# Attention 1: scores computed twice, once as rows for the maxima and once turned for the exponentials

### Which function is being tuned?

```python
def _L1_xattn_ref(x, context, Wq, Wk, Wv, Wo, bo):   # x (32, 56, 128), context (32, 1500, 96)
    HEADS, DIM_HEAD = 16, 64
    SCALE = DIM_HEAD ** (-0.5)
    q = (x @ Wq).reshape(B, N, HEADS, DIM_HEAD).transpose(0, 2, 1, 3)
    k = (context @ Wk).reshape(B, M, HEADS, DIM_HEAD).transpose(0, 2, 1, 3)
    v = (context @ Wv).reshape(B, M, HEADS, DIM_HEAD).transpose(0, 2, 1, 3)
    dots = jnp.einsum('bhnd,bhmd->bhnm', q, k) * SCALE
    attn = jax.nn.softmax(dots, axis=-1)
    out = jnp.einsum('bhnm,bhmd->bhnd', attn, v)
    return out.transpose(0, 2, 1, 3).reshape(B, N, HEADS * DIM_HEAD) @ Wo + bo
```

### What was edited?

The function `attend_heads` is written anew. A context is now 24 slots: 12 tiles of 125 keys for each half of the rows (448 rows, `hr`). The maxima are taken from a single score product of the high parts for each unit and bank (21 of 500 columns for a context, one context ahead). Their negatives, split in two, are turned by one transpose and put, masked by unit, into 16 more rows of the queries; the keys have ones in these rows, so that the turned scores come out with the shift added. The turned scores (keys on partitions, three products of 448 columns a slot) go through two exponentials, one written as fp32r, one as fp32, and their difference is the low part, taken by VectorE in even slots and by GpSimd in odd ones. The transposes of probabilities, the division of 1500 columns a unit, and the copies out of PSUM are gone. The values have a column of ones, so that row 96 of the sums is the denominator; it goes by a small transfer to 112 partitions, through a reciprocal, to a tensor in device memory and back to 96 partitions, and GpSimd multiplies the sums by it. The loops stay unrolled. The call passes the new tensor `dens` (64 x 448).

```diff
+    units, slots, lag, deep, R = width // P, 2 * KT, 4, 3, 6
+    rows, hr = BANKS * units, width // 2
...
+        def sequences(step):
+            for n in range(-1, B):
+                for j in range(slots):
+                    step(n, j)
+            for j in range(18):
+                step(B, j)
+        def row_products(n, j):
+            return range(min(rows, rows * j // 18), min(rows, rows * (j + 1) // 18)) if n + 1 < B else ()
...
+            def quotients(h):                                  # sync engine
+                s = h % 2
+                sp.wait_ge(o_kept, h + 1)
+                sp.dma_start(den[:, s, :], o_sb[C:CO, s, :]).then_inc(den_in, 16)
+                sp.wait_ge(inverted, h + 1)
+                sp.dma_start(dens[h, :].rearrange("(p f) -> p f", f=4), inv[:, s, :]).then_inc(inv_out, 16)
+                sp.wait_ge(inv_out, 16 * (h + 1))
...
+                sp.dma_start(rec[:, s, :], dens[h:h + 1, :].broadcast_to([C, hr])).then_inc(rec_in, 16)
...
+            def normalise(h):                                  # GpSimd, at steps 13 and 1
+                pool.tensor_tensor(on_t[i % 2][:, n % 2, h % 2 * hr:(h % 2 + 1) * hr], o_sb[0:C, h % 2, :], rec[:, h % 2, :],
+                                   ALU.mult).then_inc(normed, 1)
+            def low_part(v):                                   # GpSimd: odd slots; VectorE has the same for even ones
+                pool.wait_ge(exped, 2 * v + 2)
...
+                pool.tensor_tensor(p_lo[:, v % R, :], prob[:, v % 4, :], p_hi[:, v % R, :].bitcast(F32), ALU.subtract
+                                   ).then_inc(low_odd, 1)
...
-                    for n, (part, w) in enumerate(((qhi, 0), (qhi, 1), (qlo, 0))):
-                        m = pe.matmul(ps_s[:, k, 0:BK], part[:, b, h, rows], cxt[:, h, w, keys], start=(n == 0),
-                                      stop=(n == 2))
+                if v >= BANKS:
+                    pe.wait_ge(maxed, v - BANKS + 1)
+                pe.matmul(ps_s[:, k, 0:BK], qhi[0:C, i % 2, s, u * P:(u + 1) * P],
+                          cxt[0:C, n % deep, 0, k * BK:(k + 1) * BK], start=True, stop=True).then_inc(scored, 1)
...
+            def turned_scores(n, j):
+                if j == 0:
+                    pe.wait_ge(shifted, n + 1)
+                if v >= 3:
+                    pe.wait_ge(exped, 2 * (v - 2))
+                out = turned_at[v % 3][0:NK, 0:hr]
+                pe.matmul(out, cxt[0:C + 16, r, 0, keys], qhi[0:C + 16, i % 2, s, at], start=True, stop=False)
+                pe.matmul(out, cxt[0:C, r, 0, keys], qlo[:, i % 2, s, at], start=False, stop=False)
+                pe.matmul(out, cxt[0:C, r, 1, keys], qhi[0:C, i % 2, s, at], start=False, stop=True).then_inc(turned, 1)
+            def sums(v):
+                if t == 0 and h > 0:
+                    pe.wait_ge(o_kept, h)
+                pe.wait_ge(low_odd if v % 2 else low_even, v // 2 + 1)
+                pe.matmul(ps_o[0:CO, 0:hr], cn_hi[:, b, t, :], p_hi[:, v % R, :], start=(t == 0), stop=False)
+                pe.matmul(ps_o[0:C, 0:hr], cn_lo[:, b, t, :], p_hi[:, v % R, :], start=False, stop=False)
+                pe.matmul(ps_o[0:CO, 0:hr], cn_hi[:, b, t, :], p_lo[:, v % R, :], start=False, stop=(t == KT - 1)
+                          ).then_inc(summed, 1)
...
+            def step(n, j):                                    # TensorE
+                v = slots * n + j
+                if live(v):
+                    turned_scores(n, j)
+                for x in row_products(n, j):
+                    row_scores(n + 1, x)
+                if live(v - lag):
+                    sums(v - lag)
+                if projects(n, j, 16):
+                    project(n // 2 - 1)
+                q = asks_of(n, j)
+                if q is not None:
+                    queries(n // 2 + 1, q)
+                if j == 20 and n + 1 < B:
+                    shifts(n + 1)
...
+                act.activation(p_hi[:, v % R, :], src, ACT.Exp).then_inc(exped, 1)       # ScalarE, each slot
+                act.activation(prob[:, v % 4, :], src, ACT.Exp).then_inc(exped, 1)
```

More of the change, by code:

```diff
@@ L972, in _, with attend_heads @@
             pairs(act, half)
[L975 to L992, removed]
+def attend_heads(nc, g, name, ctx_d, ctx_t, dens, ob, a_w, vo):
+    heads, hq, nq, width = HEADS, TC // PAIR, HEADS // (TC // PAIR), HEADS * L
+    units, slots, lag, deep, R = width // P, 2 * KT, 4, 3, 6
+    rows, hr = BANKS * units, width // 2
+    total = slots * B
+    asks = (5, 7, 9, 11)
+    dp = hr // 4
@@ L993, in attend_heads @@
     with ExitStack() as ctx:
         st = Stage(nc, ctx, name + "m")
[L995 to L1001, removed]
+        cxt = st.sb("cxt", [C + 16, deep, 2, S], F32R)
@@ new lines, in attend_heads @@
+        raw = st.sb("raw", [NK, KT * C])
+        cn_hi, cn_lo = st.sb("cn_hi", [NK, 2, KT, CO], F32R), st.sb("cn_lo", [NK, 2, KT, C], F32R)
+        qhi, qlo = st.sb("qhi", [C + 16, 2, 2, width], F32R), st.sb("qlo", [C, 2, 2, width], F32R)
+        prob = st.sb("prob", [NK, 4, hr])
+        p_hi, p_lo = (st.sb(n, [NK, R, hr], F32R) for n in ("p_hi", "p_lo"))
+        bank_max, neg_max = st.sb("bank_max", [P, 2, units, BANKS]), st.sb("neg_max", [P, units])
+        shift, at_unit = st.sb("shift", [P, 16], F32R), st.sb("at_unit", [16, units])
@@ L1002, in attend_heads @@
+        o_sb, rec = st.sb("o_sb", [CO, 2, hr]), st.sb("rec", [C, 2, hr])
+        den, inv = st.sb("den", [dp, 2, 4]), st.sb("inv", [dp, 2, 4])
         on_t = [st.sb("on_t", [C, 2, width]), g.xn[0:C, :, :].rearrange("p t d -> p (t d)").rearrange(
@@ L1004, in attend_heads @@
         ps_s = st.ps("ps_s", [P, BANKS, 512])
-        ps_t = [st.ps(f"ps_t{n}", [P, 512]) for n in range(BANKS)]
+        turned_at = [st.ps(f"turned_at{n}", [P, 512]) for n in range(3)]
         ps_o, ps_q = st.ps("ps_o", [P, 512]), st.ps("ps_q", [P, 512])
[L1007 to L1012, removed]
+        keys_in = [st.sem(f"keys_in{h}") for h in range(deep)]
@@ new lines, in attend_heads @@
+        (prepared, vals_in, keys_high, keys_low, vals_high, vals_low, scored, maxed, combined, max_high, max_split,
+         shift_made, shifted, turned, exped, low_even, low_odd, summed, o_kept, den_in, inverted, inv_out, rec_in, normed, q_made, q_high,
+         q_kept, projected, out_kept) = (st.sem(x) for x in (
+             "prepared", "vals_in", "keys_high", "keys_low", "vals_high", "vals_low", "scored", "maxed", "combined",
+             "max_high", "max_split", "shift_made", "shifted", "turned", "exped", "low_even", "low_odd", "summed",
+             "o_kept", "den_in", "inverted", "inv_out", "rec_in", "normed", "q_made", "q_high", "q_kept", "projected", "out_kept"))
@@ L1013, in attend_heads @@
         ctx_v = ctx_d.rearrange("b (p t) c -> p b (t c)", t=KT)
+        prepared_all = 5
         block = ctx.enter_context(nc.Block())
[L1016 to L1028, removed]
@@ L1048, in load_vals @@
             def load_vals(n):
[L1049 to L1053, removed]
-            load_vals(0)
[L1055 to L1064, removed]
@@ L1065, in _ @@
-            for b in range(2):
-                sp.wait_ge(keys_in[b], 16 * NP)
-            sp.wait_ge(vals_in, 32 * 2 * NP)
+                for part in SPLIT:
+                    sp.dma_start(raw[part, :], ctx_v[part, n, :]).then_inc(vals_in, 16)
+            def quotients(h):
[5 more added lines that the diff above has]
+                sp.wait_ge(inv_out, 16 * (h + 1))
+                if h >= 2:
+                    sp.wait_ge(normed, h - 1)
+                sp.dma_start(rec[:, s, :], dens[h:h + 1, :].broadcast_to([C, hr])).then_inc(rec_in, 16)
@@ new lines, in _ @@
+            load_keys(0)
+            load_vals(0)
+            load_keys(1)
+            load_keys(2)
+            for n in range(-1, B + 1):
+                if n >= 1:
+                    quotients(2 * n - 1)
+                if n + 2 < B:
+                    sp.wait_ge(vals_low, BANKS * (n + 2))
+                    load_vals(n + 2)
+                if 0 <= n < B:
+                    quotients(2 * n)
+                    if n + 3 < B:
+                        sp.wait_ge(turned, slots * (n + 1))
+                        load_keys(n + 3)
@@ L1069, in _ @@
+            for r in range(deep):
+                sp.wait_ge(keys_in[r], 16 * len(range(r, B, deep)))
+            sp.wait_ge(vals_in, 32 * B)
+            sp.wait_ge(rec_in, 32 * B)
         @block.gpsimd
         def _(pool):
[L1071 to L1077, removed]
@@ L1093, in divide @@
[L1093 to L1112, removed]
@@ L1114, in _, with keys_hi @@
[L1114 to L1118, removed]
+            def keys_hi(n, c):
+                at = slice(c * BK, (c + 1) * BK)
+                pool.wait_ge(keys_in[n % deep], 16 * (n // deep + 1))
+                pool.tensor_tensor(cxt[0:C, n % deep, 0, at], cxt[0:C, n % deep, 1, at].bitcast(F32),
```

(221 more changed lines are left out.)

143 lines of the change are left out of this document (72 added, 71 removed).

### What does the profiler show before the change?

The page is one execution under the profiler, slowest core; times in us unless marked ns, Lnnn a source line. Parts: engine busy times, 40 slices in busy tenths (PEclk is TensorE's granted clock), DMA queues, the critical chain, the costliest instruction groups (busy, mean ns, idle before and its releaser), DMA issues. The chain is left out here.

```text
span 4447.2 us, 83400 instructions
## 1 busy us (share of the span) xinstructions
PE 3863.2 (87%) x30821; PEld 3216.6 (72%) x30821; DVE 3315.1 (75%) x6324; ACT 2488.7 (56%) x5601; POOL 2077.4 (47%) x2160
## 2 busy tenths in 40 slices
PE   6799999985799999999999867778699999985883
PEld 5577777764799999999999855556477777764752
DVE  1688888866577777777777688898688888875656
ACT  4366666652466666666666556666366666663431
POOL 0223222221577777777777566677223222322500
PEclk7799999996899999999999988899699999996996
DMA  9454554530101001000010100000345445534092
GB/s 342 109 115 105 116 120 106 112 82 8 31 22 32 27 27 32 27 27 27 27 32 27 27 22 20 20 1 1 90 112 121 112 106 121 118 70 113 1 205 55
DMA packets 102313, 318.67 MB, mean 72 GB/s; under 512 B 35494, under 2 KB 44376, under 8 KB 101912
## 3 DMA queue, kind: packets, MB, share of 16 engines
q1 hardware_dynamic: 98328, 294.91, 28.1%
q10 hardware_dynamic: 3584, 18.43, 1.1%
HBM read 146.27 MB, written 19.54 MB: 37 GB/s over the span
## 5 line engine op out<-in xcount | busy, mean ns | idle before, releaser
L1099 POOL TENSOR_TENSOR a1m_prob<-a1m_prob,a1m_den 128x500 f32<-128x500 f32 x672 | 666.2, 1018 | 303.5 <-DVE a1m_den L1253 303.5
L1279 ACT ACTIVATE a1m_prob<-a1m_ps_s,a1m_neg_max 128x500 f32<-128x500 f32 x672 | 446.9, 674 | 486.1 <-DVE a1m_neg_max L1232 486.1
L1229 DVE TENSOR_REDUCE a1m_bank_max<-a1m_ps_s 128x1 f32<-128x500 f32 x672 | 451.9, 678 | 231.6 <-PE a1m_ps_s L1147 231.2
L809 DVE TENSOR_REDUCE a2m_bank_max<-a2m_ps_s 112x1 f32<-112x500 f32 x768 | 481.3, 669 | 86.0 <-PE a2m_ps_s L679 83.7
L809 DVE TENSOR_REDUCE a0m_bank_max<-a0m_ps_s 112x1 f32<-112x500 f32 x768 | 481.6, 669 | 85.3 <-PE a0m_ps_s L679 82.1
L1180 PE MATMUL a1m_ps_o<-a1m_prob_t,a1m_cn 125*96 125x256 f32 (+1 forms) x3456 | 502.8, 299 | 0.4 <-DVE a1m_prob_t L1241 0.4
L1180 PEld LDWEIGHTS a1m_ps_o<-a1m_prob_t,a1m_cn 125*96 125x96 f32 x3456 | 467.5, 161 | 33.2 <-issue 0.6
L1147 PE MATMUL a1m_ps_s<-a1m_cxt,a1m_qhi 96*128 96x500 f32 x1344 | 435.0, 405 | 3.2 <-ACT a1m_prob L1279 1.8
L910 ACT ACTIVATE a0m_prob_t<-a0m_ring 125x448 f32<-125x448 f32 x768 | 382.1, 548 | 94.7 <-PE a0m_ring L633 93.5
L910 ACT ACTIVATE a2m_prob_t<-a2m_ring 125x448 f32<-125x448 f32 x768 | 382.1, 549 | 89.5 <-PE a2m_ring L633 88.3
L1241 DVE TENSOR_TENSOR a1m_prob_t<-a1m_ps_t,a1m_prob_t 125x512 fp32r<-125x512 f32 x672 | 420.2, 680 | 1.5 <-ACT a1m_prob_t L1290 1.4
(11 more groups left out here) (748 smaller groups left out, 8469.9 us busy)
## 6 DMA issues: line engine op xcount, KB each, us to landing
a0m_ks<-a0m_k_hi SPq DMA_DIRECT2D x256, 187.5 KB
a2m_ks<-a2m_k_hi SPq DMA_DIRECT2D x256, 187.5 KB
a0m_ks<-a0m_k_lo SPq DMA_DIRECT2D x128, 187.5 KB
a2m_ks<-a2m_k_lo SPq DMA_DIRECT2D x128, 187.5 KB
ctx_t<-pro_tr ACTq DMA_DIRECT2D x32, 562.5 KB
a0m_raw<-ctx_t SPq DMA_DIRECT2D x32, 562.5 KB
a1m_cxt<-ctx_t SPq DMA_DIRECT2D x32, 562.5 KB
a2m_raw<-ctx_t SPq DMA_DIRECT2D x32, 562.5 KB
```

The source lines that it names most:

```text
L809: dve.tensor_reduce(bank_max[:, h % 2, u, c:c + 1], ps_s[0:ur, c, 0:BK], AX.X, ALU.max).then_inc(maxed, 1)
L1099: pool.tensor_tensor(prob[:, s, at], prob[:, s, at], den[:, s:s + 1].broadcast_to([P, BK]), ALU.mult).then_inc(divided, 1)
L1229: dve.tensor_reduce(bank_max[:, s, k:k + 1], ps_s[:, k, 0:BK], AX.X, ALU.max).then_inc(bank_maxed, 1)
L1279: act.activation(prob[:, s, k * BK:(k + 1) * BK], ps_s[:, k, 0:BK], ACT.Exp, bias=neg_max[:, s:s + 1], accum_out=bank_den[:, s, k:k + 1]). ...
```

### How fast was the old version?

| | |
|---|---|
| median of three runs | 4450.69 us |
| profiled execution, its own time / its span | 4448.94 us / 4447.2 us |
| busy over the whole span | PE 87%, VectorE 75%, ScalarE 56%, GpSimd 47% |
| score products of this stage (L1147) | first start at 1165.2 us, last at 2522.8 us |
| that is, for each of the 32 contexts | 42.4 us |
| this stage's products and transposes in PE records, for each context | 63 scores, 84 transposes, 108 sums, 16 queries, 16 projections |

### What was predicted before the run?

TensorE was taken as the bound: 42.4 to 38.6 us a context saves 122 us over 32 (160 at 0.20 a product); against 14, some 10 and 19 us of costs, 80 to 120 gained: 4355 us, range 4305 to 4430.

### Faster or slower?

Run time went down by 2.7%.

The changed kernel takes 4326.51 us (median of four runs, 4324.75 to 4331.86) against 4450.94 us before: 124.4 us less, a ratio of 0.9729 with a 95% interval of 0.971 to 0.9748. The profiled execution took 4326.5 us with a span of 4324.7 us.

What follows compares the result with a forecast made beforehand.

Steps and rivals of the forecast that it cites:

- TensorE's work per context: Attention on PE: 144 products of 448 columns, 21 row products and 3.7 us take 38.6 us a context, before 42.4.
- Its 0.208: Price in us of one product of 448 columns on PE, estimated between 256 and 500 columns; 144 make 30.0 us.
- The lower 0.20: Alternative price in us of one 448-column product on PE; with it the gain over 32 contexts would be 160 us.
- Its 3.7: PE time in us per context for queries and projections, the remainder of the old context, said to stay.
- The exposed first maxima: Stage start: the first context's 21 reductions at 0.678 us, exposed ahead of its turned scores, cost 14 us.
- The last quotient's three transfers: End of the stage: the last quotient's three transfers cost some 10 us.
- The waits at 64 half contexts: Sums wait for their single PSUM bank to be copied, perhaps 0.3 us at each half context, 19 us.
- The other engines stay under TensorE: Per context ScalarE takes 29 us, VectorE about 26 and GpSimd about 29, all under PE.
- The slower rival: Late low parts or exponentials hold PE: 768 slots at 1.85 us, not 1.6, kernel near 4540 us; chance of slower 0.09.

### Why was the prediction right?

The forecast was 4355 us in a range of 4305 to 4430, and 4326.5 was measured. The main cause is the one it named: TensorE bounds this attention, and the rewriting gives it less work for each context. A context went from 42.4 us to 37.95 (24 of the 768 slots, whose starts lie 1213 us apart from first to last; a slot is one tile of 125 keys for half of a context's rows), with PE busy 395.6 of 400 us before and 395.9 after, at the same full clock. Two runs show it as a cause: with the scores for the maxima taken in three products again the changed kernel took 4605 us, 156 us slower than before the change; and with the 84 transposes of a context issued twice the kernel before took 272 us more, 0.101 us for each.

- **TensorE's work per context, forecast 38.6 us.** This is the term that was mis-sized. Priced by starts after the change, 144 products of 448 columns at 0.204 us are 29.4, 21 row products (the scores for the maxima) at 0.23 are 4.8, and queries and projections take 3.35 (four queries of 0.78 and a projection of 3.57 for a pair of contexts, each counted with the 0.08 us by which it delays the next product): 37.55. The forecast had 30.0 (0.208 each), 4.9 and 3.7. Its 0.208 came from a straight line between 256 and 500 columns whose upper end was too high: in the row of nine products that it read, the first two took 0.53 us and later pairs 0.45. The lower 0.20 that it also named was nearer. Its 3.7 was a remainder of the old context's 42.4 us, and so held waits of the old kernel too (14.9 us between 1195 and 2500 us, transposes that waited for VectorE's low parts). Over 32 contexts the difference is 33 us.
- **The exposed first maxima, forecast 14 us: 19.8 us.** The 21 reductions took 12.4 us, less than thought, but VectorE first writes the rows of ones (5 us), and the small chain of the shift follows (the negative maxima, which a transpose turns so that they can be added to the scores).
- **The last quotient's three transfers, forecast 10 us.** They do cost about that: with the shift's transpose moved one slot later, leaving them out took the kernel from 4336.0 to 4324.0 us, and its end from 21.1 to 10.7. But the old kernel had as long an end of its own (20.2 us from its last score, 21.2 from the last turned score now), so the net is about 1 us. The forecast charged the new end and did not credit the old one.
- **The waits at 64 half contexts, where the sums need their one PSUM bank copied out, forecast 19 us: nearly nothing.** The weight load there waited 0.2 us at most, 6.6 us over 30 times. Another wait took the place, which the forecast did not have: TensorE stands 14.3 us before the transpose of the shift, over 16 times. VectorE's two tiny operations before it take 0.17 us each alone, and up to 1.9 and 2.05 us beside GpSimd. The 16 contexts in which TensorE waits are the 16 in which the second of them took 1.15 us or more.
- **The other engines stay under TensorE: right, by less than forecast.** VectorE and GpSimd were put at 26 and 29 us of a context and took 31.3 and 31.1 (952.5 and 945.8 of 1155 us, times 37.95). VectorE's low part takes 0.59 us at best and 1.11 on average. How little room is left showed when one of the three turned products was left out: TensorE was freed from 157 us, and 88 came back. VectorE and GpSimd were then at 89% and 88%, and TensorE waited for the shift and the low parts.
- **The slower rival, slots of 1.85 us held up by late low parts: not seen.** A slot takes 1.58 us.

Added up from rows after the result: 42.4 less 37.55 is 4.85 us a context, 155 us for 32, less 13 for waits within the steady part (0.4 us a context), 20 for the start and 1 for the end: 121, against 124 measured. The forecast's own sum was 80 to 120 us gained. Against its lower end the work was charged 33 us too much, the half contexts 19 and the end 9; the start was charged 6 too little, and the 13 of waits were not foreseen.

### What carries over to other kernels?

Where one engine is full, count its instructions per unit of work and price them by the distance of their starts in a dense stretch; computing scores twice can be cheaper than turning the result, if the second copy needs only one product (with three, this one was 156 us slower than before the change). Give the old kernel's start and end the same scrutiny as the new one's, since only the difference counts. A tiny operation in a chain that the bound engine waits for is not tiny when it can be held up by a neighbour, and moving it by a slot may only move the wait.

### What did the runs show of the hardware?

Some VectorE operations on SBUF last until GpSimd's operation beside them ends, out of all proportion to their size. The timeline of the changed kernel, in two contexts:

```profile
1329.19 1.03 DVE L1296 CAST a1m_shift<-a1m_neg_max 128x7 fp32r<-128x7 f32 x1
1330.25 2.05 DVE L1298 TENSOR_TENSOR a1m_shift<-a1m_neg_max,a1m_shift 128x7 fp32r<-128x7 f32 x1
...
1830.28 1.40 POOL L1091 TENSOR_TENSOR a1m_cxt<-a1m_cxt,g_zeros 96x500 fp32r<-96x500 f32 x1
...
1830.92 0.79 DVE L1296 CAST a1m_shift<-a1m_neg_max 128x7 fp32r<-128x7 f32 x1
1831.74 0.17 DVE L1298 TENSOR_TENSOR a1m_shift<-a1m_neg_max,a1m_shift 128x7 fp32r<-128x7 f32 x1
```

The second cast of seven columns ends at 1831.71, right after GpSimd's operation at 1831.68; with GpSimd idle at the start of the stage it took 0.17 us. Of the 32 casts of this line, 30 end so, 0.03 us after an operation of GpSimd, and take 0.79 to 1.88 us. The Trainium skill, SBUF — State Buffer, section "Who interferes with whom", says that the two engines share a port pair under an exclusive lock, and that for some forms, casts in a two-port mode among them, the one that issues first has the pair for its whole instruction while the other blocks; the trace agrees, with 0.79 us against 0.17.

TensorE's granted clock fell to the lower of its two levels after idle times, but not after each. In the kernel that left the denominators' three transfers and the reciprocal out (4351.5 us) it fell after 1.77 us of idleness (products 0.57 us long instead of 0.37, for some 3 us), and at the end of the stage of the changed kernel after 8.77 us (the projection 7.17 us instead of 3.72, at a granted clock of 0.50). The length of the idle time alone does not decide it. Of the 16 waits of 1.77 to 1.90 us in the kernel without the transfers, 10 were followed by slow products and 6, of 1.78 to 1.90 us, were not; the changed kernel had one of 1.9 us and 15 of 0.80 to 0.85, and none was. And the same 1.64 us before the last projection cost one kernel without the transfers its full clock and the other, with the shift a slot later, not:

```profile
2432.70 6.59 PE L1242 MATMUL a1m_ps_q<-g_xn,a_vo 96*128 96x112 f32 x32 [1.64 <-POOL g_xn L1123]
```

```profile
2413.23 3.83 PE L1242 MATMUL a1m_ps_q<-g_xn,a_vo 96*128 96x112 f32 x32 [1.64 <-POOL g_xn L1123]
```

What tells these apart was not tried. Nor was it settled why the shift meets GpSimd for longer in one kernel than in another: among four kernels with the same work on TensorE the turned scores spanned 1213 to 1243 us.
